# A four-stage network on one core: the Delta stage's scaling and norming on ScalarE, its masks in one pass, and its end interleaved with the next stage

## The edit

The norming of the Delta stage's input tiles moves from GpSimd to ScalarE (Identity with a scale and a bias per partition; GpSimd makes the bias). The scaling of values by beta moves from VectorE to ScalarE, in four activations, one per head, behind the gate. The two masks lie side by side in one tile, and one VectorE instruction writes both masked products, which now lie in one tile `rows`. The norming of output rows becomes a function of its own: it is called two slots earlier than before for groups 0 to 6, and chunk by chunk for group 7. The next stage's norm of token groups 0 and 2 is called ten slots before the end; its first turn (in banks 2 and 3), the turn's two parts and the first two weight splits are issued inside the last seven slots of the Delta stage. Its second turn stands behind its first two gate products.

```diff
     def ln_gpsimd(self, e, unmet, G):
 ...
+        e.tensor_tensor(k.negmean[:, tiles], k.negmean[:, tiles], k.rstd[:, tiles], ALU.mult).then_inc(*norm["shift"].did(G))
+
+    def ln_scalar(self, e, unmet, G):
 ...
         for b in range(B):
 ...
-            e.tensor_scalar(self.ln[G % 2][:, b, :], k.xr[:, t, :], k.negmean[:, t:t + 1], k.rstd[:, t:t + 1],
-                            ALU.add, ALU.mult).then_inc(*norm["normed"].did(G, b))
+            e.activation(self.ln[G % 2][:, b, :], k.xr[:, t, :], ACT.Identity, bias=k.negmean[:, t:t + 1], scale=k.rstd[:, t:t + 1]
+                         ).then_inc(*s["normed"].did(G, b))
 # Delta.gpsimd
-            if slot == LAST_SLOT - 5:
+            if slot == LAST_SLOT - 10:
                 self.guests["gpsimd"](e, unmet, [norm["turned"](QB - 1, KT - 1)])
 ...
-            Go, ostep = self.output(slot)
-            if Go is not None and ostep == 0:
 ...
+            Go, left = divmod(slot - LAG_S - TPG, TPG)
+            if left == 0 and 0 <= Go < QB - 1:
+                self.normalise(e, unmet, Go, range(TPG))
+            c = slot - LAG_S
+            if self.chunk(c) and c // TPG == QB - 1:
+                self.normalise(e, unmet, QB - 1, range(c % TPG, c % TPG + 1))
+
+    def normalise(self, e, unmet, Go, part):
 ...
+        e.tensor_scalar(os_[:, span, :], os_[:, span, :], 1.0 / DV, None, ALU.mult).then_inc(*s["o_eps"].did(Go, last))
 ...
+        for i in part:
+            c = Go * TPG + i
+            e.tensor_tensor(os_[:, i, :], os_[:, i, :], self.ss[c % SUMS][:, 0:DH], ALU.add).then_inc(*s["o_sc"].did(c))
 ...
+        e.tensor_tensor(os_[:, span, :], os_[:, span, :], k.half_power[:, 0:DH * len(part)].rearrange("p (c h) -> p c h", c=len(part)),
+                        ALU.pow).then_inc(*s["o_pow"].did(Go, last))
 ...
+        for i in part:
+            rows = heads(self.on[Go % 2][:, i, :])
+            e.tensor_tensor(rows, rows, bcast(os_[:, i, :], DV, DH), ALU.mult).then_inc(*s["o_norm"].did(Go, i))
 # Delta.tensor
+            if slot == LAST_SLOT - 7:
+                self.guests["first_tensor"](e, unmet)
 # Delta.scalar
+            if slot == LAST_SLOT - 6:
+                self.guests["turn_scalar"](e, unmet, 0)
+            if slot == LAST_SLOT - 4:
+                for n in range(2):
+                    self.guests["split_scalar"](e, unmet, n)
 ...
                 e.activation(self.gate[c % GATES][:, :], vg_bank[:, HV:2 * HV], ACT.Silu).then_inc(*s["gate"].did(c))
+                for w in unmet(s["beta"](c), s["tx_mm"](c - KEEP) if c >= KEEP else None):
+                    e.wait_ge(*w)
+                for h in range(DH):
+                    m = e.activation(self.keep[c % KEEP][:, 3:5, h * DK:(h + 1) * DK],
+                                     vg_bank[:, h * DV:(h + 1) * DV].rearrange("p (v d) -> p v d", v=2), ACT.Copy,
+                                     scale=self.beta[c % 2][:, h:h + 1])
+                m.then_inc(*s["bv"].did(c))
 ...
             if G is not None and step == 1:
+                if G:
+                    self.ln_scalar(e, unmet, G)
 # Delta.vector
-            if slot == LAST_SLOT - 5:
+            if slot == LAST_SLOT - 10:
                 self.guests["vector"](e, unmet)
+            if slot == LAST_SLOT - 6:
+                self.guests["turn_vector"](e, unmet, 0)
+            if slot == LAST_SLOT - 4:
+                self.guests["next_vector"](e, unmet, slice(0, TPG - 1))
+                for n in range(2):
+                    self.guests["split_vector"](e, unmet, n)
 ...
-                e.tensor_tensor(keep[:, 3:5, :].rearrange("p v (h d) -> p h v d", h=DH),
-                                vg_bank[:, 0:HV].rearrange("p (h v d) -> p h v d", h=DH, v=2),
-                                be[:, :].rearrange("p (h o u) -> p h o u", o=1, u=1).to_broadcast([P, DH, 2, DK]), ALU.mult
-                                ).then_inc(*s["bv"].did(c))
 ...
-                e.tensor_tensor(heads(self.keep[c % KEEP][:, 0, :]), prod[:, 0, :, :],
 ...
-                e.tensor_tensor(self.a_rows[c % 2][:, :, :], prod[:, 1, :, :],
 ...
+                first, last = 5 * (c % KEEP), 5 * KEEP + c % 2
+                e.tensor_tensor(self.rows[:, first:last + 1:last - first, :].rearrange("p a (h t) -> p a h t", h=DH),
+                                prod_bank[:, 0:2 * QK].rearrange("p (h a t) -> p a h t", h=DH, a=2),
+                                k.masks[:, :, :].rearrange("p a (o t) -> p a o t", o=1).to_broadcast([P, 2, DH, CH]), ALU.mult
                                 ).then_inc(*s["a_rows"].did(c))
 ...
+                    if Go == QB - 1 and b == 0:
+                        self.guests["next_vector"](e, unmet, slice(TPG - 1, TPG))
 # Ffn.tensor
+                if p == 0 and n == 2:
+                    for w in unmet(*self.before):
+                        e.wait_ge(*w)
+                    turn(1)
 # Ffn.scalar (the vector side has the same order)
-        turn(0)
-        split_weights(0)
-        turn(1)
-        for n in range(1, 8):
-            split_weights(n)
+        if not self.early:
+            self.turn_scalar(e, unmet, 0)
+            for n in range(2):
+                self.split_scalar(e, unmet, n)
+        for n in range(2, 8):
+            if n == 4:
+                self.turn_scalar(e, unmet, 1)
+            self.split_scalar(e, unmet, n)
 # build
-        first = Ffn(k, "f1_", attention.updated, attention.ends(), 2)
+        first = Ffn(k, "f1_", attention.updated, attention.ends(), (0, 1))
 ...
-        second = Ffn(k, "f2_", delta.updated, delta.ends(), 1)
+        second = Ffn(k, "f2_", delta.updated, delta.ends(), (0, 2), delta.front_end())
```

More of the change, by code:

```diff
@@ L211, in __init__ @@
         self.k, self.slots, self.tiles, self.x_ready = k, slots, tiles, x_ready
-        self.s = k.shared_signals("ln_", tag, "stats moments eps negmean rstd normed turned")
+        self.s = k.shared_signals("ln_", tag, "stats moments eps negmean rstd shift normed turned")
     def slot(self, i):
@@ L841, with __init__ @@
     BESIDE = {(GROUPS - 2, 1): 0, (GROUPS - 2, 2): 1, (GROUPS - 1, 0): 2, (GROUPS - 1, 1): 3}
-    def __init__(self, k, tag, x_ready, before, ahead):
-        self.k, self.before, self.ahead, self.guests = k, before, ahead, {}
+    def __init__(self, k, tag, x_ready, before, ahead, early=None):
+        self.k, self.before, self.ahead, self.guests, self.early = k, before, ahead, {}, early
         with ExitStack() as ctx:
@@ L906, in ahead_vector @@
     def ahead_vector(self, e, unmet):
-        for p in range(self.ahead):
+        for p in self.ahead:
             self.ln.vector(e, unmet, p)
@@ L914, in ahead_gpsimd, with next_vector, turn_bank, first_tensor @@
             e.wait_ge(*w)
-        for p in range(self.ahead):
+        for p in self.ahead:
             self.ln.gpsimd(e, unmet, p)
+    def next_vector(self, e, unmet, part):
+        self.ln.vector(e, unmet, 1, part)
+    def turn_bank(self, p, kt):
+        return self.k.bank[kt + 2 if p == 0 and self.early else kt]
+    def first_tensor(self, e, unmet):
+        for kt in range(KT):
+            self.ln.tensor(e, unmet, 0, kt, self.turn_bank(0, kt), None)
+    def turn_scalar(self, e, unmet, p):
+        s = self.s
+        for kt in range(KT):
+            for w in unmet(self.ln.s["turned"](p, kt), *(self.early["tokens"] if p == 0 and self.early else self.before),
+                           s["hidden_mm"](p - 3, 1) if p >= 3 else None):
+                e.wait_ge(*w)
+            e.activation(self.xT[p % 3][:, 0, kt, :], self.turn_bank(p, kt)[:, :], ACT.Copy).then_inc(*s["xT_hi"].did(p, kt))
+    def turn_vector(self, e, unmet, p):
+        s, x = self.s, self.xT[p % 3]
+        for kt in range(KT):
+            for w in unmet(s["xT_hi"](p, kt)):
+                e.wait_ge(*w)
+            e.tensor_tensor(x[:, 1, kt, :], self.turn_bank(p, kt)[:, :], x[:, 0, kt, :], ALU.subtract).then_inc(*s["xT_lo"].did(p, kt))
+    def split_scalar(self, e, unmet, n):
+        k = self.k
+        free = self.before if not self.early else self.early["first_weights" if n < 2 else "weights"]
+        for w in unmet(k.s["ffn_w_in"](), *free):
+            e.wait_ge(*w)
+        e.activation(self.w_parts[0][:, n, :, :], k.ffn_w[:, n, :, :], ACT.Copy).then_inc(*self.s["w_hi"].did(n))
+    def split_vector(self, e, unmet, n):
+        for w in unmet(self.s["w_hi"](n)):
+            e.wait_ge(*w)
+        e.tensor_tensor(self.w_parts[1][:, n, :, :], self.k.ffn_w[:, n, :, :], self.w_parts[0][:, n, :, :], ALU.subtract
+                        ).then_inc(*self.s["w_lo"].did(n))
     def gpsimd(self, e, unmet):
         k, s = self.k, self.s
-        for p in range(self.ahead, 3):
-            self.ln.gpsimd(e, unmet, p)
+        for p in range(3):
+            if p not in self.ahead:
+                self.ln.gpsimd(e, unmet, p)
         for p in range(GROUPS):
@@ L951, in state_output @@
                 m.then_inc(*s["cu_mm"].did(j, half))
```

(85 more changed lines are left out.)

43 lines of the change are left out of this document (14 added, 29 removed).

## The program it belongs to

```python
x = x + attn_a(layernorm(x))
x = x + ffn(layernorm(x))
x = x + attn_b(layernorm(x))        # the Delta stage
x = x + ffn(layernorm(x))

# attn_b: h = silu(conv4(xn)); q, k = l2norm(h @ Wq), l2norm(h @ Wk); v = h @ Wv
#         beta = sigmoid(h @ Wb); g = h @ Wg; 4 heads; per chunk:
kb = kc * bc[:, None]
A  = tril(kb @ kc.T, -1)
U  = solve_triangular(eye + A, vc * bc[:, None] - kb @ S, lower=True)
o  = qc @ S + tril(qc @ kc.T) @ U
S  = S + kc.T @ U
# then out = rmsnorm(o) * norm_w * silu(g), and out @ Wo

# ffn, per step t over 64 rows of x:
ft, it, gt = sigmoid(xt @ wf.T + c @ uf.T + bf), sigmoid(xt @ wi.T + c @ ui.T + bi), tanh(xt @ wc.T + c @ uc.T + bc)
c = ft * c + it * gt
# h = tanh(x @ wo.T + c_final @ uo.T + bo)
```

## The kernel as it stood

| what | value |
| --- | --- |
| time, median of 3 runs | 1347.2 us (1346.46 to 1348.31) |
| profiled execution, its own time | 1354.21 us |
| profiled execution, span | 1352.1 us |
| granted TensorE clock, mean | 0.952 |
| busy over the span: PE, DVE, ACT, POOL | 88%, 63%, 46%, 30% |
| busy in 830 to 860 us: PE, DVE, ACT, POOL | 19.92, 16.31, 9.61, 21.04 us of 30 |
| busy in 980 to 1010 us: PE, DVE, ACT, POOL | 28.92, 23.72, 13.13, 14.95 us of 30 |
| busy in 1140 to 1160 us: PE, DVE, ACT, POOL | 14.26, 6.59, 3.34, 1.72 us of 20 |

### Profiler output for the unedited kernel

The page is one execution under the profiler, slowest core; times in us unless marked ns, Lnnn a source line. Parts: engine busy times, 40 slices in busy tenths (PEclk is TensorE's granted clock), DMA queues, the critical chain, the costliest instruction groups (busy, mean ns, idle before and its releaser), DMA issues. The chain is left out here.

```text
span 1352.1 us, 32378 instructions
## 1 busy us (share of the span) xinstructions
PE 1193.1 (88%) x13506; PEld 744.2 (55%) x13506; DVE 853.9 (63%) x1879; ACT 628.1 (46%) x1289; POOL 400.7 (30%) x632
## 2 busy tenths in 40 slices
PE   6769999999999999998999957768898787599995
PEld 3334444444444444444888844436676666388884
DVE  5756767676787887844553466787786632265346
ACT  4336666676666666667322334323343222152223
POOL 5411414142200000003531135555445331343210
PEclk9889999999999999998999977888999899799998
DMA  6882425354544444100000000111111110000003
GB/s 204 158 196 35 88 38 91 50 83 60 83 49 49 61 55 60 19 2 1 1 0 1 24 8 9 28 31 34 35 35 37 31 31 8 1 1 0 0 1 124
DMA packets 78753, 61.65 MB, mean 46 GB/s; under 512 B 41360, under 2 KB 65552, under 8 KB 78480
## 3 DMA queue, kind: packets, MB, share of 16 engines
q1 hardware_dynamic: 77456, 57.18, 23.7%
q10 hardware_dynamic: 1152, 2.41, 0.6%
HBM read 38.20 MB, written 20.97 MB: 44 GB/s over the span
## 5 line engine op out<-in xcount | busy, mean ns | idle before, releaser
L728 ACT ACTIVATE weights<-psum 128x512 f32<-128x512 f32 (+1 forms) x608 | 322.7, 584 | 160.3 <-PE psum L629 158.3
L778 DVE TENSOR_REDUCE maxima<-psum 128x1 f32<-128x512 f32 (+3 forms) x432 | 262.5, 664 | 52.4 <-PE psum L551 51.4
L629 PE MATMUL psum<-q_stack,k_stack 99*128 99x512 bf16 (+3 forms) x768 | 223.3, 327 | 1.3 <-ACT weights L728 1.1
L551 PE MATMUL psum<-k_stack,q_stack 96*128 96x512 bf16 (+3 forms) x768 | 212.7, 328 | 2.3 <-DVE maxima L778 2.0
L646 PE MATMUL psum<-weights,v_rows 128*17 128x512 f32 (+3 forms) x1536 | 161.2, 491 | 0.1
L523 POOL TENSOR_TENSOR residual<-residual,att_o 128x256 f32<-128x256 f32 x32 | 23.2, 725 | 355.9 <-DVE att_o L811 355.9
L966 PE MATMUL psum<-f_xT,f_weights_hi 128*128 128x512 f32 x384 | 122.4, 400 | 2.0 <-DVE f_hidden L1100 2.0
L778 DVE TENSOR_REDUCE negmax<-psum 128x1 f32<-128x384 f32 (+3 forms) x176 | 102.4, 636 | 28.7 <-PE psum L551 27.0
L1067 DVE TENSOR_TENSOR f_state<-f_gates 128x512 f32<-128x512 f32 x32 | 28.2, 881 | 142.1 <-POOL f_gates L929 86.5
L629 PEld LDWEIGHTS psum<-q_stack,k_stack 99*128 99x128 bf16 x768 | 72.3, 98 | 82.7 <-ACT weights L728 38.0
L1016 ACT ACTIVATE f_gates<-psum,ffn_biases 128x512 f32<-128x512 f32 x72 | 49.4, 689 | 141.0 <-PE psum L972 131.9
(11 more groups left out here) (164 smaller groups left out, 2210.9 us busy)
## 6 DMA issues: line engine op xcount, KB each, us to landing
qk_parts<-a_parts SPq DMA_DIRECT2D x32, 384.0 KB, 4.0
q_stack<-qk_parts SPq DMA_DIRECT2D x90, 128.0 KB, 7.3
k_stack<-qk_parts SPq DMA_DIRECT2D x90, 128.0 KB, 8.0
residual<-in_x SPq DMA_DIRECT2D x8, 512.0 KB, 7.4
out_x<-residual SPq DMA_DIRECT2D x8, 512.0 KB, 2.9
ffn_weights<-in_ffn_w ACTq DMA_DIRECT2D x1, 2048.0 KB, 9.0
systems<-d_a_rows SPq DMA_DIRECT2D x32, 64.0 KB, 1.8
d_systems<-systems SPq DMA_DIRECT2D x4, 512.0 KB, 3.5
```

Source lines behind the costliest of these rows:

```text
L551: m = e.matmul(out[:, i * width:(i + 1) * width], self.qst[st][0:self.ROWS, h, qb * P:(qb + 1) * P], self.kst[st][0:self.ROWS, h, k0:k0 + ...
L629: m = e.matmul(out[:, j * width:(j + 1) * width], self.kst[st][0:self.ROWS + self.MAX_ROWS, h, kb * P:(kb + 1) * P], self.qst[st][0:self.R ...
L728: e.activation(self.weights[n % 2][:, heads[0]:heads[-1] + 1, 0:width], bank[self.score_bank[n, i]][:, 0:len(heads) * width].rearrange("p ...
L778: e.tensor_reduce(to, bank[self.bank[item]][:, 0:len(heads) * width].rearrange("p (h x) -> p h x", h=len(heads)), AXIS_X, ALU.max, negate= ...
```

## Timing with the edit

Change in run time: -1.7%.

The changed kernel takes 1326.9 us (median of four runs, 1325.2 to 1327.9) against 1347.8 us for the kernel before beside it; the ratio is 0.9827, with a 95% interval of 0.98 to 0.9854. It is faster by 1.7 to 1.8%: 21 us by the medians, 23 to 24 us by the two ratios; 30 us were forecast.

A forecast was written before the change was run, and what follows sets the result against it. A POOL and VectorE round trip was taken to bound early Delta slots, with TensorE nearly full from slot 16 and waiting for POOL's last output norming at the end; 1347.2 - 13 - 17 = 1317 us, range 1302 to 1331.

The forecast's parts named there:

- GpSimd's norming delays the key factors, and with them TensorE: Early Delta slots: norming four tiles takes 2.17 us before the key factors; moving it saves about 1.9 us per group.
- With the scaling on ScalarE, the products of values and gates stop waiting for their bank: Delta stage, products of L1439: most of their 9.0 us wait for VectorE to release their bank should go.
- the bound of 1.1: Delta stage: four small scaling activations on ScalarE cost at most 4 x 0.284 = 1.1 us, where VectorE took 0.42.
- The front gains 13 us net: Delta stage over seven groups: savings from moved norming and scaling, less later waits for ScalarE, net 13 us.
- the step on ScalarE's norming in the later slots: Delta stage from slot 16: a group's turn may wait 1.5 to 2 us for ScalarE's norming, behind w_u.
- The hand-over gains 17 us: Delta's end to second gated stage: last turns and output products follow directly, gate products begin near 1165, gaining about 17 us.
- a cost of 1.5 us: Second gated stage: one turn of about 1.5 us moves behind the first gate products.
- The way to be slower: Delta stage: ScalarE as serial link delays L1439 products (22 us) and turns (12 us), giving about 1364 us; slower: chance 0.04.

## Afterwards

### Why the prediction came out as it did

The forecast was 1317 us, with 1302 to 1331 as its range; the kernel takes 1326.9 us. Direction and range held. The time missed by 10 us, the gain by 6 to 9 (21 us by the medians, 23 to 24 by the ratios, against 30). The failed step is a term that the sum did not have: the new order also acts in the first gated stage, and costs 6 to 7 us there.

The main cause of the gain is that two waits on GpSimd's queue went. At the end of the Delta stage the last output norming no longer stands behind the next stage's norm: from the last chain product to the next stage's first gate product it takes 13.3 us instead of 33.4. In the early slots the norming of the input tiles no longer stands ahead of the key factors, for which VectorE waits 3.26 us in a group instead of 4.87. With the new end, the gated stages' new order, and the front as before, the kernel took 1342.1 us, 0.9% under the kernel before (1354.2 us beside it). The front, that is the norming and the scaling on ScalarE and the joined masks, brings the ratio from 0.9909 to 0.9819, another 0.9%.

*GpSimd's norming delays the key factors, and with them TensorE.* Right, and more than the forecast had: about 1.9 us were to go from a group of four early slots, and a group became 3.1 us shorter (22.25 to 19.12 us between the projections of chunks 4 and 8). With only the norming put back on GpSimd it is 22.15 us, and the kernel took 1333.9 us instead of 1328.6 beside it, its early gain being 3.5 us instead of 13.5. So the norming is the larger part of the early gain. Of the front's 12 us in the end it is only 5.3, since on ScalarE it makes later turns wait; the other 7, by difference, belong to the scaling and the joined masks, and no run tells these two apart.

*With the scaling on ScalarE, the products of values and gates stop waiting for their bank.* Right: 9.0 us of idle time before them became none. Four activations took 0.92 us together, against the bound of 1.1.

*The front gains 13 us net.* The net is about that: with the front put back the ratio is 0.9909 instead of 0.9819, some 12 us. But the step on ScalarE's norming in the later slots was sized too low: 1.5 to 2 us for a turn were counted. A turn waits 2.57 us in each of slots 16, 20 and 24, 7.7 us together. With the norming moved ahead of the copy of w_u (the solved rows, which come from a slot's last products) these waits are 0, 0.66 and 0.66 us, and the kernel took 1322.4 us, ratio 0.9765, about 7 us less by the ratios. In the traces 4 to 6 us of it are won across the Delta stage, and that much this order costs; the rest arose in the first gated stage, which the move doesn't touch.

In the trace of the changed kernel the products behind the wait are slowed as well: the four projections that take 1.14 us took 1.89 after the wait in slot 20. That slowness is the granted clock. It is 1.00, 2.4 GHz, over the 8 us up to the turn in slot 20, and 0.64 over the 4.7 us after TensorE's wait of 2.57 us, partly at its lower level of 1.2 GHz. The two stretches, with the clock behind the five busy times:

```profile
936.30:944.30 8.00, 5.51 (x173) 3.87 (x168) 7.25 (x20) 4.89 (x16) 2.29 (x5) 1.00 0.13 21
944.30:949.00 4.70, 4.62 (x77) 3.97 (x78) 2.15 (x7) 2.87 (x7) 0.29 (x1) 0.64 0.02 5
```

Not every such wait has this price. In the kernel with the first gated stage in its old order the same turn waits the same 2.57 us after as much work, the clock stays at 1.00, and the projections take 1.14 us. Its same two stretches:

```profile
931.20:939.20 8.00, 5.51 (x173) 3.87 (x168) 7.22 (x20) 4.89 (x16) 2.31 (x5) 1.00 0.15 23
939.20:943.90 4.70, 4.62 (x80) 3.23 (x80) 2.15 (x7) 3.64 (x12) 0.29 (x1) 1.00 0.02 5
```

The Trainium skill, page "TensorE: Matmul & The Clock Gate", Part 1, says that the default is the throttled state and that activity releases it; the first pair of rows agrees in that the clock fell after a pause, while in the second it did not fall.

*The hand-over gains 17 us*, as the last turns and output products follow directly. The mechanism was right and the size too small: it is 20.1 us. With the next stage begun only after the Delta stage, the hand-over still shrinks by 16.4 us and the kernel took 1332.0 us, ratio 0.9834 (0.9802 to 0.9866), an interval that overlaps that of the changed kernel. So GpSimd's order is the larger part, 12 us up to the end of the output products; by difference of the timelines the turn that moved behind the gate products gives about 4 and the early turn and splits about 4. The forecast wrote that turn down as a cost of 1.5 us; placed behind two gate products it instead took a norm and a turn out of the way.

*Left out.* The forecast had no term for the first gated stage, which got the same new order of turns and splits. That stage has no chain to begin in: TensorE, which used to turn a second group there, now waits 2.26 us for the first weight's split, its first pass runs at 0.77 of the full clock, against 0.87 before, and the stage ends 6 us later than its first gate product accounts for. With the old order in that stage alone the kernel took 1322.7 us, ratio 0.9766, about 7 us less by the ratios; across the stage itself the traces show 5.5 to 6. So the parts are about 12 us from the front and 20 from the hand-over, less 7 in the first gated stage: 25, near the 21 to 24 measured, against 13 and 17 forecast. This missing term is the miss; the hand-over's surplus of 3 us paid part of it by luck.

*The way to be slower* was ScalarE as the serial link, its activations holding back each product of values and gates and its norming each turn. The first did not come about: no idle time is left before these products. The second came about in three of the seven turns, 2.57 us each, where none of the three had waited before.

Left open: from chunk 17 to chunk 31 the chain is 6.0 us shorter in one trace of the changed kernel and 4.5 in another, 2.7 with only the norming put back, and 1.5 with the front put back. Much of this is idle time put down to issue, up to 1.78 us at a time, that stands elsewhere: in the kernel before TensorE has 7.8 us of it from the projections of chunk 16 to the chain's chunk 17 and 13.5 us from there to chunk 31, in the changed kernel 11.5 and 6.9. So part of the 6.2 us lost in the first of these stretches comes back in the second, and from chunk 16 to chunk 31 the changed kernel loses 0.2 us in one trace and 3.2 in the other. These idle times stand before the same products in both executions of the changed kernel; what TensorE does in them no run shows.

### What to carry to other kernels

When work moves to another engine, look up the instruction that it will stand behind on that engine's list, in every phase of the stage: ScalarE had room in each slot, but in the later slots the norming sat behind a copy that waits for the slot's last products. When a helper is shared by two stages, price its new order in both; here the reordering paid where a chain hid it and cost 6 to 7 us where none did. A milestone table against the kernel before shows such gains and losses apart, but a stage is judged by the difference across it, not by where it ends.

### What the runs showed of the hardware

- The same wait of 2.57 us on TensorE, after the same 5.51 us of work in 8 us at the full clock, was followed by a granted clock of 0.64 over the next 4.7 us in one kernel and of 1.00 in another. Where it fell, four projections took 1.89 us instead of 1.14. With a wait of 0.66 us at the same place they took 1.15 us.
- An activation with a scale and a bias per partition is longer than a plain one: 600 ns on average for 128x256 (four in 2.08 us), where the plain copy of 128x256 out of the products' bank took 382. The Trainium skill, page "ScalarE: Activation LUTs", section "What ACT_TABLE_LOAD costs", puts each such operand at about 93 ns more; the trace has 218 ns for the two, nearly that, though here the source differs too.
- GpSimd's power took 2.93 us for 128x16 and 1.04 us for 128x4, so that four calls by chunk cost 1.2 us more than one by group. In the last group the first of the four normings was done ahead of the chain's last product and the last one at 1149.9 us, and no product of TensorE is shown waiting for GpSimd there.
